# A sandwich layer of attention and routed experts: other load order, split gate and up products, one-pass combining

### What does this kernel compute?

```python
x = x + layernorm(attention(layernorm(x)))      # softmax over each sequence, 16 heads
u = layernorm(x)
dist = sqrt(max(|u|^2 + |c|^2 - 2 u.c, 1e-12))  # to 8 centroids
w, sel = top_k(dist, 2);  w = softmax(w)
for e in range(8):
    h = silu(u @ Wg[e] + bg[e]) * (u @ W1[e] + b1[e])
    out += weight_of(e) * (h @ W2[e] + b2[e])
x = x + layernorm(out)                          # layernorm: eps = 1e-5
```

### What was edited?

- SyncE loads w2 and b2 after the parts of sequence 5, not ahead of those of sequence 1. The copies of the last weight rows (w_drop) move from sequences 3 and 4 to 1 and 2, and the bias rows from the end to sequences 3 and 4.
- In the stages from 1 on, rounding of q and k moves from slot 3 to slot 4 on ScalarE, and the rest of it from slot 3 to slot 5 on VectorE.
- Gate and up: each float32 product becomes three products of rounded operands (hi by hi, hi by lo, lo by hi). POOL splits the 16 weight pieces in stages 3 to 7; ScalarE's copy of a token tile rounds it, and VectorE subtracts to get the rest.
- TensorE reads the expert's number tile by tile, and not four at once; the first four are read before the first token tiles are transposed.
- The two results of a token lie side by side in ys. VectorE combines them in one pass with weights that aren't normalized, and the layernorm's epsilon is scaled by the square of the weights' sum instead. Reading back is shared by SyncE's and ScalarE's queues, in groups of 2, 4, 4, 4 and 2 row tiles. The root is on ScalarE, and VectorE adds all groups but the first.

```diff
-    FILLS = 10
+    FILLS = 12
+    E_BASE = 2.718281828459045
-    GROUP = 4
-    NG = NT // GROUP
+    GROUPS = [(0, 2), (2, 6), (6, 10), (10, 14), (14, 16)]
+    NG = len(GROUPS)
+    BY_POOL = 1
...
+        w_hi = sb("w_hi", [128, 2, E, H], fp32r)
-        xtT = sb("xtT", [128, 3, 128])
+        xtT_hi = sb("xtT_hi", [128, 3, 128], fp32r)
+        xtT_lo = sb("xtT_lo", [128, 3, 128], fp32r)
-        w_top = sb("w_top", [128, 2, NT])
-        y_in = sb("y_in", [128, 2, NT, D])
-        y_mix = sb("y_mix", [128, NT, D])
-        moe = y_mix
+        e_base = sb("e_base", [128, NT])
+        eps_u = sb("eps_u", [128, NT])
+        std = sb("std", [128, NT])
+        y_in = qk_parts[:, :, :, :, :].bitcast(fp32).rearrange("p a b c t -> p (a b c t)")\
+            .rearrange("p (t k d) -> p t k d", k=2, d=D)
+        moe = sb("moe", [128, NT, D])
...
+            def bias_row(f):
+                e, m = f // 2, f % 2
+                if f == 0:
+                    sp.wait_ge(gu_here, 2 * 16)
+                with nc.allow_non_contiguous_dma("bias rows"):
+                    sp.dma_start(w_gu[KEEP:D, m, e, :].rearrange("a (c p) -> a c p", c=HC),
+                                 (bg, b1)[m][:, e:e + 1, :].rearrange("p a c -> a c p")).then_inc(gu_bias_here[f // 4], 16)
...
             sp.dma_start(w_gu[:, 0, :, :], wg.rearrange("e d h -> d e h")).then_inc(gu_here, 16)
             sp.dma_start(w_gu[:, 1, :, :], w1.rearrange("e d h -> d e h")).then_inc(gu_here, 16)
-            sp.dma_start(w2_sb[0:HP, :, :, :], w2.rearrange("e (c p) d -> p e c d", p=HP)).then_inc(w2_here, 16)
-            sp.dma_start(w2_sb[HP:HP + 1, :, 0, :], b2.rearrange("(a e) d -> a e d", a=1)).then_inc(w2_here, 16)
             sp.wait_ge(pads_done, 2)
             sp.dma_start(xs[DUMMY:ROWS, :], pad_rows[:, :]).then_inc(dummy_here, 16)
             for b in range(1, NB):
                 send_parts(b)
                 load_parts(b)
                 if b in (3, 4):
-                    m, w = b - 3, (wg, w1)[b - 3]
+                    for f in range(8 * (b - 3), 8 * (b - 2)):
+                        bias_row(f)
+                if b == 5:
+                    sp.dma_start(w2_sb[0:HP, :, :, :], w2.rearrange("e (c p) d -> p e c d", p=HP)).then_inc(w2_here, 16)
+                    sp.dma_start(w2_sb[HP:HP + 1, :, 0, :], b2.rearrange("(a e) d -> a e d", a=1)).then_inc(w2_here, 16)
+                if b in (1, 2):
+                    m, w = b - 1, (wg, w1)[b - 1]
                     sp.dma_start(w_drop[:, m, :, :], w[:, KEEP:D, :].rearrange("e a h -> a e h").to_broadcast([128, E, H]))\
                         .then_inc(drop_here, 16)
-            sp.wait_ge(gu_here, 2 * 16)
-            with nc.allow_non_contiguous_dma("bias rows"):
-                for e in range(E):
-                    for m, bias in enumerate((bg, b1)):
-                        sp.dma_start(w_gu[KEEP:D, m, e, :].rearrange("a (c p) -> a c p", c=HC),
-                                     bias[:, e:e + 1, :].rearrange("p a c -> a c p")).then_inc(gu_bias_here, 16)
...
+            for g in range(0, NG, 2):
+                lo, hi = GROUPS[g]
+                sp.dma_start(y_in[:, lo:hi, :, :], ys[256 * lo:256 * hi, :].rearrange("(t p k) d -> p t k d", p=128, k=2))\
+                    .then_inc(y_here[g], 16)
             for g in range(NG):
-                for k in range(2):
-                    first = k * TOK + g * GROUP * 128
-                    sp.dma_start(y_in[:, k, g * GROUP:(g + 1) * GROUP, :],
-                                 ys[first:first + GROUP * 128, :].rearrange("(t p) d -> p t d", p=128))\
-                        .then_inc(y_here[g], 16)
-            for g in range(NG):
-                sp.wait_ge(out_ready, g + 1)
-                for b in range(GROUP // T * g, GROUP // T * (g + 1)):
+                sp.wait_ge(out_ready[g], 1)
+                for b in range(GROUPS[g][0] // T, GROUPS[g][1] // T):
                     sp.dma_start(out[b].rearrange("(t p) d -> p t d", p=128), out_sb[:, T * b:T * b + T, :])\
                         .then_inc(out_sent, 16)
...
             def transpose_xt(i):
                 pe.wait_ge(xt_in[i % XBUF], 16 * (i // XBUF + 1))
-                need(pe, xtT_ready, i if i >= 3 else 0)
+                need(pe, xtT_lo_ready, i if i >= 3 else 0)
                 nc.tensor.transpose(bank_xtT(i)[:, 0:128], xt[:, i % XBUF, 0:D], ident[:, :])\
                     .then_inc(xtT_ps, 1)
 
             def gate_up(i, e):
-                pe.wait_ge(xtT_ready, i + 1)
+                pe.wait_ge(xtT_lo_ready, i + 1)
                 need(pe, h_ready, i - 1)
                 for m in range(2):
-                    last = nc.tensor.matmul(bank_gu(i, m), xtT[:, i % 3, :], w_gu[:, m, bass.ds(e, 1), :],
-                                            start=True, stop=True)
+                    nc.tensor.matmul(bank_gu(i, m), xtT_hi[:, i % 3, :], w_hi[:, m, bass.ds(e, 1), :], start=True, stop=False)
+                    nc.tensor.matmul(bank_gu(i, m), xtT_hi[:, i % 3, :], w_drop[:, m, bass.ds(e, 1), :].bitcast(fp32r), start=False,
+                                     stop=False)
+                    last = nc.tensor.matmul(bank_gu(i, m), xtT_lo[:, i % 3, :], w_hi[:, m, bass.ds(e, 1), :],
+                                            start=False, stop=True)
                 last.then_inc(gu_ps, 1)
...
+            def load_expert(table, first, at):
+                _, some = nc.values_load_multi_w_load_instructions(table[0:1, 0, at:at + 1], engines=[mybir.EngineType.PE],
+                                                                   min_val=0, max_val=E - 1)
+                experts[first + at] = some[0]
...
                     if s == NB - 1:
+                        pe.wait_ge(table_a_ready, 1)
+                        for i in range(4):
+                            load_expert(table_a, 0, i)
                         pe.wait_ge(exp_done, 2 * (PAIRS * NB - 2))
                         transpose_xt(0)
...
-            pe.wait_ge(folded, NF)
-            pe.wait_ge(gu_bias_here, NF * 16)
+            pe.wait_ge(w_lo_done, NF)
             pe.wait_ge(w2_here, 2 * 16)
-            pe.wait_ge(table_a_ready, 1)
-            experts = {}
-
-            def load_experts(table, first, at):
-                _, some = nc.values_load_multi_w_load_instructions(table[0:1, 0, at:at + 4], engines=[mybir.EngineType.PE],
-                                                                   min_val=0, max_val=E - 1)
-                for j, e in enumerate(some):
-                    experts[first + at + j] = e
-
-            load_experts(table_a, 0, 0)
             pe.wait_ge(exp_done, NU * NB)
             last_b = NB - 1
             for i in range(TILES + 2):
-                if i % 4 == 2 and i + 2 < FIRST:
-                    load_experts(table_a, 0, i + 2)
+                if 2 <= i and 4 <= i + 2 < FIRST:
+                    load_expert(table_a, 0, i + 2)
                 if i == FIRST - 2:
                     pe.wait_ge(table_b_ready, 1)
-                if i >= FIRST - 2 and (i + 2 - FIRST) % 4 == 0 and i + 2 < TILES:
-                    load_experts(table_b, FIRST, i + 2 - FIRST)
+                if FIRST <= i + 2 < TILES:
+                    load_expert(table_b, FIRST, i + 2 - FIRST)
...
-                if p == 3 and s >= 1 and s + 2 < NB:
+                if p == 4 and s >= 1 and s + 2 < NB:
                     round_qk(s + 2)
...
-            act.wait_ge(delta_ready, 1)
-            nc.scalar.activation(e_delta[:, :], delta[:, :], ACT.Exp).then_inc(e_delta_ready, 1)
-
-            def weight_first(g):
-                act.wait_ge(y_here[g], 32)
-                if g == 0:
-                    act.wait_ge(w_ready, 1)
-                for t in range(GROUP * g, GROUP * (g + 1)):
-                    last = nc.scalar.activation(y_mix[:, t, :], y_in[:, 0, t, :], ACT.Copy, scale=w_top[:, 0, t:t + 1])
-                last.then_inc(mix_ready, 1)
+            nc.scalar.preload_act_table(ACT.Sqrt)
+            for n in range(XBUF):
+                act.wait_ge(y_sent[n], 16 * ((TILES - n + XBUF - 1) // XBUF))
+            for g in range(1, NG, 2):
...
+            def root_moe(g):
+                act.wait_ge(moe_var, g + 1)
+                at = slice(*GROUPS[g])
+                nc.scalar.activation(std[:, at], var_eps["moe"][:, at], ACT.Sqrt).then_inc(moe_std, 1)
 
             def scale_moe(g):
                 act.wait_ge(shift_ready, g + 1)
-                for t in range(GROUP * g, GROUP * (g + 1)):
+                for t in range(*GROUPS[g]):
                     last = nc.scalar.activation(moe_n[:, t, :], moe[:, t, :], ACT.Identity, bias=shift[:, t:t + 1],
                                                 scale=rstd["moe"][:, t:t + 1])
                 last.then_inc(moe_n_ready, 1)
-            weight_first(0)
-            weight_first(1)
             for g in range(NG):
-                if g + 2 < NG:
-                    weight_first(g + 2)
```

(161 more changed lines are left out.)

### What did one profiled run look like?

The page is one execution under the profiler, slowest core; times in us unless marked ns, Lnnn a source line. Parts: engine busy times, 40 slices in busy tenths (PEclk is TensorE's granted clock), DMA queues, the critical chain, the costliest instruction groups (busy, mean ns, idle before and its releaser), DMA issues.

```text
span 305.1 us, 4911 instructions
## 1 busy us (share of the span) xinstructions
PE 205.4 (67%) x1096; PEld 151.7 (50%) x1096; DVE 191.5 (63%) x644; ACT 183.2 (60%) x709; POOL 132.0 (43%) x163
## 2 busy tenths in 40 slices
PE   1697129777776876775773599999999999970000
PEld 1464026554544654454552377766777777750000
DVE  3278148989899898988999265663433343330960
ACT  0579437998989799898987333333433333332670
POOL 3333000444346665435455506375773333351371
PEclk9997555555575555555555599999999999995555
DMA  5884444393755133242330421232222110005522
GB/s 139 234 282 128 158 124 155 111 279 105 209 186 173 35 105 122 87 138 37 3 37 1 98 44 46 71 108 73 63 59 55 52 47 26 28 12 154 123 69 69
DMA packets 37604, 30.87 MB, mean 101 GB/s; under 512 B 9341, under 2 KB 34616, under 8 KB 37576
## 3 DMA queue, kind: packets, MB, share of 16 engines
q1 hardware_dynamic: 34982, 26.29, 31.4%
q0 software_dynamic: 2272, 4.27, 4.2%
q10 hardware_dynamic: 322, 0.00, 0.1%
HBM read 20.95 MB, written 10.05 MB: 102 GB/s over the span
## 4 chain that ended last, share of the span: by engine, by line
DVE 37%; PE 36%; SPq 11%; issue 6%; DMA 6%; ACT 1%; POOL 1%; POOLq 0%
DVE neg_max L807 18%; PE psum L503 16%; PE psum L520 8%; SPq L338 5%; PE psum L511 4%; PE psum L404 2%; PE psum L445 2%; DMA qk_parts<-parts_far 2%; PE psum L496 2%; DMA parts_far<-part_lo 2%; DVE y_mix L1125 2%; SPq L302 1%; DVE x_all L846 1%; DMA y_in<-ys 1%; DVE rows L858 1%
## 5 line engine op out<-in xcount | busy, mean ns | idle before, releaser
L662 ACT ACTIVATE psum<-psum,neg_max 128x256 f32<-128x256 f32 x256 | 116.0, 479 | 12.7 <-DVE neg_max L807 12.6
L807 DVE TENSOR_REDUCE neg_max<-psum 128x2 f32<-128x512 f32 x128 | 81.2, 682 | 20.3 <-PE psum L445 20.3
L662 ACT ACTIVATION_READ_ACCUMULATOR psum<-psum,neg_max 128x1 f32 x256 | 61.4, 240 | 0.0
L503 PE MATMUL psum<-w_gu,xtT 128*128 x156 | 54.3, 471 | 6.3 <-DVE h_sb L994 3.6
L1223 POOL DMA_INDIRECT ys<-y_rows,xt x39 | 38.0, 974 | 42.1 <-ACT y_rows L689 37.3
L445 PE MATMUL psum<-qk_parts 32*128 32x256 f32 x224 | 37.6, 484 | 25.0 <-ACT psum L662 15.3
L994 DVE TENSOR_TENSOR h_sb<-psum,silu 128x342 f32<-128x342 f32 x39 | 20.1, 515 | 54.4 <-ACT silu L684 54.4
L1175 POOL DMA_INDIRECT xs<-rows,pos_u x32 | 32.0, 1000 | 33.9 <-DVE pos_u L896 26.3
L684 ACT ACTIVATE silu<-psum 128x342 f32<-128x342 f32 x39 | 17.8, 456 | 45.0 <-PE psum L503 45.0
L445 PEld LDWEIGHTS psum<-qk_parts 32*128 32x128 f32 x224 | 23.8, 300 | 39.2 <-ACT psum L662 16.9
L503 PEld LDWEIGHTS psum<-w_gu,xtT 128*128 128x128 f32 x156 | 27.5, 196 | 16.3 <-issue 9.1
(11 more groups left out here) (164 smaller groups left out, 307.7 us busy)
## 6 DMA issues: line engine op xcount, KB each, us to landing
qk_parts<-parts_far SPq DMA_DIRECT2D x28, 256.0 KB, 3.7
xt<-xs SPq DMA_DIRECT2D x39, 66.0 KB, 1.9
y_in<-ys SPq DMA_DIRECT2D x8, 256.0 KB, 4.5
parts_far<-part_hi SPq DMA_DIRECT2D x7, 256.0 KB, 2.1
parts_far<-part_lo SPq DMA_DIRECT2D x7, 256.0 KB, 2.1
w_gu<-in_wg SPq DMA_DIRECT2D x1, 1368.0 KB, 8.4
w_gu<-in_w SPq DMA_DIRECT2D x1, 1368.0 KB, 11.8
w_sb<-in_w SPq DMA_DIRECT2D x1, 1368.0 KB
```

The costliest lines, as they stand in the source:

```text
L503: last = nc.tensor.matmul(bank_gu(i, m), xtT[:, i % 3, :], w_gu[:, m, bass.ds(e, 1), :], start=True, stop=True)
L662: last = nc.scalar.activation(scores, scores, ACT.Exp, bias=neg_max[:, s % 2, 2 * p + i, half:half + 1], accum_out=row_sum[:, s % 2, at:at ...
L807: nc.vector.tensor_reduce(neg_max[:, s % 2, 2 * p + i, :], pair_banks(n)[:, i, :].rearrange("p (h m) -> p h m", h=2), AX.X, ALU.max, negat ...
```

### How fast was the old version?

| what | before |
|---|---|
| median of 3 runs (lowest to highest), us | 306.58 (305.13 to 306.91) |
| the profiled execution's own time, us | 306.9 |
| its span, us | 305.1 |
| busy in the span: PE, DVE, ACT, POOL, us | 205.4, 191.5, 183.2, 132.0 |
| attention stages, by the rec_sum steps of the chain at 45.64 and 151.50 us (six stages) | 17.6 us each |
| granted TensorE clock in attention (40 to 160 us) and in the expert loop (180 to 275 us) | 0.50 to 0.54, and 1.00 |
| wait of neg_max (L807) for the scores (L445), longest, us | 11.2 |
| gap ("issue") ahead of the first gate product, at 171.05 us | 1.40 |
| fold (L1218) on POOL, mean ns, x16 | 900 |
| silu (L684), xtT (L679) and y_rows (L689) of a tile on ACT, mean ns | 456, 272, 277 |
| h_sb (L994) and hT (L1000) of a tile on DVE, mean ns | 515, 548 |

### What was predicted before the run?

The prediction took VectorE to pace attention stages 1 to 7 and TensorE to bound the expert loop. Its terms summed as 306.6 - 8.5 - 11.5 - 3 + 2 - 2.5 = 283 us, range 275 to 292.

### What happened to the run time?

New time over old: 0.942, so faster.

The kernel went from 306.55 us (305.13 to 306.91, 4 runs) to 288.37 us (286.64 to 290.13, 4 runs): ratio 0.942, interval 0.937 to 0.947. The profiled execution took 288.9 us, its span 287.0.

What follows compares the result with a forecast made beforehand.

Steps and rivals of the forecast that it cites:

- the largest term of the sum: Expert loop, gate and up: one-pass products remove 0.3 us from each of 39 tiles, minus 11.5 us.
- Start, "minus 8.5 us": Start: with w2 loaded later, sequence 1's q and k parts leave about 7.7 us sooner, flights perhaps shorter; minus 8.5 us.
- Gate and up, "removes 0.3 us from 39 tiles, 11.5 us": Expert loop: six one-pass products of 342 columns take 0.74 to 0.86 us, against 1.15 us; minus 11.5 us.
- Reads, "minus 3": Expert loop: a gap of 0.57 us at every fourth tile shrinks when reads come singly; minus 3 us.
- POOL's split of the weights, "zero": Attention stages 1 to 7: 16 pieces of some 1.5 us fit POOL's idle time, VectorE's 17.6 us pace stays; zero.
- Early reads of the first four numbers, "free there the 1.40 us": Ahead of the expert loop: the earlier register read frees 1.40 us, which five POOL pieces may take back; net zero.
- VectorE in the loop, "plus 2": Expert loop: VectorE gains a subtraction of about 0.3 us, and transposes of h come tightly behind its copy; plus 2 us.
- Tail, "minus 2.5": End: ScalarE's 1.28 us of weighting goes and the last group shortens, while adds go to VectorE; minus 2.5 us.
- The rival, a granted clock of 1.2 GHz through the loop and 355 us: Expert loop: less TensorE work and new VectorE waits lower the clock, tiles take about 3.9 us; slower, chance 0.03.

### Why was the prediction right, and where its reasons were wrong?

The forecast was 283 us, range 275 to 292; measured were 288.37 us, from 306.55. Direction and range held, but the largest term of the sum failed, and it was partly luck that a tail shorter than forecast, for a reason that the forecast did not have, made up for some of it.

The main cause of the measured gain of 18.2 us is the load order: VectorE's step that ends the first attention stage (rec_sum) moved from 45.64 to 36.39 us, 9.25 of the 18.1 us of the span, and with the loads of w2 and b2 put back ahead of the first parts of q and k the kernel took 299.31 us, 10.9 us more. Two smaller causes follow. The expert loop is 6.9 us shorter, most of it through single reads of the expert numbers. The end is 4.0 us shorter, 3.5 of it because POOL no longer has the last work, so that its closing instruction (DRAIN, 6.7 to 7.2 us) no longer ends the span: with POOL making the last addition the kernel took 293.25 us, 4.9 us more. The split of gate and up into products of rounded operands, which was to be the main gain, is a small loss: with float32 products again the kernel took 285.56 us (284.95 to 287.25), 2.8 us less than the changed kernel (286.64 to 290.13).

The loop shows how little the split adds. The time from the first tile's second product (the one with w2) to the last tile's, 38 tiles on, was in the four kernels

| us | float32 products | products of rounded operands |
|---|---|---|
| expert numbers read four at once | 92.3 (the kernel before) | 89.2 |
| expert numbers read singly | 87.4 | 85.8 (the changed kernel) |

With no reads in the loop it was 80.8 us.

- **Start, "minus 8.5 us" because the parts of q and k leave sooner: right.** The queue of loads held the parts; the first rec_sum moved by 9.25 us, and putting the two loads back moved it to 46.0 us again.
- **Gate and up, "removes 0.3 us from 39 tiles, 11.5 us": the step that failed.** The size was off first: a tile's six products take 0.945 us, not 0.74 to 0.86. Its 0.74 is the time of the score products (four of 256 columns in 0.74 us) scaled by columns and by the clock, and neither scaling held; where its 0.86 comes from it doesn't say. At a granted clock of 0.50 the gate products of 342 columns followed each other at 0.29 us, where the scores give 0.25; at 1.00 they followed at 0.157 us, a little over half. That score products use 32 of the 128 rows and these use all of them may be why the first scaling failed; no run shows it. The Trainium skill, page "FP8 and Floating Point Precision", section "TensorE Precision Notes", counts four passes for a true float32 product; three of four would make an estimate of 0.86 us here, from the measured 1.15 us of the float32 products, and the trace has more. But even the 0.205 us that the array saved (1.15 less 0.945) did not arrive. The prediction took TensorE's array for the limit of the tile. Once the tile is shorter, the limit is TensorE's sequencer, which takes the engine's instructions one after another and must read an expert number between its issues. Tiles alternate between about 2.1 and 2.4 us, mean 2.23; with the reads left out of the loop tiles took 2.05 us, and the kernel 283.49 us. Against float32 products with single reads (2.27 us) the split saves 0.04 us a tile, 1.6 us over the loop.
- **Reads, "minus 3" by reading the expert numbers singly: the mechanism right, and worth more than said where the products are long.** With float32 products the gap of every fourth tile vanishes: 2.47 to 2.27 us a tile in the steady part, 5.0 us over the loop. With the rounded products the same step gives 0.14 us a tile, 3.4 us over the loop (the kernel with reads of four took 290.97 us, 2.6 us more). Both parts shorten the same stretch, and the second one that comes finds part of it spent.
- **POOL's split of the weights, "zero", since it fits POOL's idle time: wrong.** It ended in time (the last piece at 163.3 us), but VectorE's short steps waited for POOL's instructions. The step that picks the experts, a comparison of 128x32, took 0.82 us, and 0.19 us in the kernel without the split; in each kernel it is this slow only where POOL works on a weight piece, and it then ends when POOL's instruction does. From the last rec_sum in attention to the counts that TensorE waits for, VectorE took 18.4 us, and 16.4 us without the split. So the first gate product stood at 165.29 us, and at 162.41 us without the split: 2.9 us lost ahead of the loop, against 1.6 us gained in it (the profiled spans are 287.0 us with the split and 285.4 without). The Trainium skill, page "GPSIMD Engine Reference", section "Specifications", says that POOL shares its SBUF interfaces with VectorE and contends with VectorE's instructions in a two-port mode or with two SBUF inputs. The traces agree in part: the pick has two inputs from SBUF, the on-chip memory, and the maximum of scores, which reads PSUM, the memory of TensorE's results, took 0.67 us in both kernels. But a step with one small tile as input (skip_far, 1x8) also went from 0.16 to 0.81 us; whether it ran in a two-port mode the traces don't show.
- **Early reads of the first four numbers, "free there the 1.40 us" of gap ahead of the first gate product: wrong.** Four single reads ahead of the first transposes held TensorE 2.62 us, 0.65 us each. Read at once they held it 1.57 us, and the first gate product came 1.67 us sooner, 0.64 of that because the positions did. The Trainium skill, page "DMA: Bandwidth & Descriptors", section "Latency and other measured facts", gives a floor of about 600 ns for such a load and says that the compiler unrolls it by four to spread it. The traces agree for the whole hold, 0.65 us for a single read and 0.39 for each of four; the load instruction alone is listed with 0.30 us, below that floor.
- **VectorE in the loop, "plus 2" for its added subtraction: 0.6 us, in one place.** The subtraction of 0.28 us costs nothing in the steady tiles that were run without reads. Where VectorE also makes the second table, two of them stand in the chain: 4.14 us from one second product to the next, against 3.57 us with float32 products.
- **Tail, "minus 2.5", argued from the weighting and a shorter last group: right in sign, wrong in reason.** The chain inside the tail didn't shorten. From the first combining step to the last shift it went from 13.5 us (280.86 to 294.39) to 16.6 us (266.76 to 283.40), since VectorE adds too and waits for ScalarE. Of the 4.0 us, 3.5 came from POOL's closing drain, which ended at 304.8 us before, 3.5 us after SyncE's last output (301.3), and ends at 277.5 us, out of the way, after.
- **The rival, a granted clock of 1.2 GHz through the loop and 355 us, didn't come:** the clock was 1.00 from 180 to 260 us.

### What carries over to other kernels?

Before you shorten the array's work in a loop with register reads, look at what the sequencer must do in a tile: here a gain of 0.2 us a tile shrank to 0.04. Work on an idle engine is not free either: POOL's split held up VectorE's short steps, and that cost more than the loop gained. Ask of every load in a queue what stands behind it: two loads that nobody needed for 100 us cost 9 to 11 us. At the end of a kernel, look at the closing instructions of each engine, and give the last work to an engine that closes quickly.

### What did the hardware show that I had not expected?

- POOL's closing drain lasts 6.7 to 7.2 us in these traces and ends about 5.9 us after POOL's last operation (298.94 to 304.8 before; 271.6 to 277.5 after). An addition of 0.72 us given to POOL as the last work of the kernel cost 4.0 us by the trace and 4.9 us by the medians.
- A single register read on TensorE takes 0.65 us of its sequencer where nothing hides it, though the load instruction itself is listed with 0.30 us; four numbers in one read take 1.57 us.
- A VectorE instruction of 0.19 us can take 0.71 to 0.95 us while POOL runs an elementwise step on a weight piece: its end falls within 0.05 us of the end of POOL's instruction, in the kernel before (97.31 and 97.26 us), in the changed one (160.57 and 160.53) and in the one with float32 products (69.14 and 69.09).
- The record of the granted clock need not fit the durations. It shows 0.98 to 1.00 in the changed kernel from 40 to 80 us, where the kernel before has 0.50. Yet four score products took 0.74 us in the chain of both, the products with wo_sb took 0.45 and 0.46 us each, and the stages were hardly shorter (17.1 and 17.6 us). In the expert loop the durations do follow the record: 0.29 us for a gate product at 0.50, 0.157 at 1.00. Why the record differs from 40 to 80 us is open; check a recorded clock on a product of known shape.
